# Bias network of a deformable attention: second-layer relus divided by query half instead of by key

**Trace summary.** The page is one execution under the profiler, slowest core; times in us unless marked ns, Lnnn a source line. Parts: engine busy times, 40 slices in busy tenths (PEclk is TensorE's granted clock), DMA queues, the critical chain, the costliest instruction groups (busy, mean ns, idle before and its releaser), DMA issues. The chain is left out here.

```text
span 3328.4 us, 51742 instructions
## 1 busy us (share of the span) xinstructions
PE 3258.4 (98%) x19002; PEld 2064.8 (62%) x19002; DVE 2517.7 (76%) x3112; ACT 2145.0 (64%) x2837; POOL 846.2 (25%) x776
## 2 busy tenths in 40 slices
PE   6999999999999999999999999999999999999999
PEld 3555555555555555555555555555488887877787
DVE  6788888888888888888888888888533346665665
ACT  5777777777777777777777777777222223662564
POOL 1222222222222222222222222222201122442333
PEclk8999999999999999999999999999999999999999
DMA  2000000000000000000000000000100001212110
GB/s 85 5 2 1 2 1 2 2 1 2 1 2 2 1 2 1 2 2 1 2 1 2 2 1 2 1 1 1 59 30 25 25 1 26 52 27 64 26 43 35
DMA packets 33543, 45.14 MB, mean 14 GB/s; under 512 B 12320, under 2 KB 25120, under 8 KB 32160
## 3 DMA queue, kind: packets, MB, share of 16 engines
q1 hardware_dynamic: 33312, 42.00, 4.4%
HBM read 24.82 MB, written 4.59 MB: 9 GB/s over the span
## 5 line engine op out<-in xcount | busy, mean ns | idle before, releaser
L779 DVE SCALAR_TENSOR_TENSOR h1l<-p,h1h 128x1024 fp32r<-128x1024 f32 x1024 | 1205.0, 1218 | 293.8 <-ACT h1h L708 293.8
L708 ACT ACTIVATE h1h<-p 128x1024 fp32r<-128x1024 f32 x1024 | 995.2, 1023 | 488.5 <-PE p L614 488.3
L855 POOL TENSOR_TENSOR xr<-col_x,col_y 128x512 bf16<-128x512 bf16 x512 | 533.9, 1043 | 1601.3 <-PE p L614 1531.9
L626 PE MATMUL ring<-h1h,w2h 128*128 128x512 f32 x2048 | 861.9, 421 | 0.5 <-ACT h L714 0.5
L628 PE MATMUL ring<-h1h,w2l 128*128 128x512 f32 x2048 | 801.5, 391 | 0.0
L627 PE MATMUL ring<-h1l,w2h 128*128 128x512 f32 x2048 | 800.9, 391 | 0.0
L787 DVE TENSOR_SCALAR h<-ring,small 128x512 f32<-128x512 f32 x1024 | 718.0, 742 | 27.8 <-PE ring L628 27.8
L714 ACT ACTIVATE h<-ring,small 128x512 f32<-128x512 f32 x1024 | 704.4, 689 | 21.0 <-PE ring L628 18.0
L626 PEld LDWEIGHTS ring<-h1h,w2h 128*128 128x128 f32 x2048 | 384.1, 188 | 493.4 <-issue 428.3
L638 PE MATMUL sim<-h,small 128*32 128x512 f32 x4096 | 545.5, 605 | 0.0
L628 PEld LDWEIGHTS ring<-h1h,w2l 128*128 128x128 f32 x2048 | 384.9, 188 | 88.5
(11 more groups left out here) (246 smaller groups left out, 2882.4 us busy)
## 6 DMA issues: line engine op xcount, KB each, us to landing
raw<-in_w SPq DMA_DIRECT2D x16, 512.0 KB, 4.4
xs<-in_x SPq DMA_DIRECT2D x4, 1024.0 KB, 9.0
ao<-in_qkw SPq DMA_DIRECT2D x16, 256.0 KB, 4.6
qhl_r<-qlo SPq DMA_DIRECT2D x16, 256.0 KB, 4.0
xbh<-xbh SPq DMA_DIRECT2D x16, 256.0 KB, 4.3
kll<-kll SPq DMA_DIRECT2D x16, 256.0 KB, 4.9
out<-xs SPq DMA_DIRECT2D x16, 256.0 KB, 2.0
ow<-in_ow SPq DMA_DIRECT2D x1, 1024.0 KB, 13.9
```

Source lines behind the costliest of these rows:

```text
L626: nc.tensor.matmul(o, w2h[:, :], h1h[:, u, cols], start=True, stop=False)
L708: nc.scalar.activation(h1h[:, 2 * (s % 2) + jb, :], p1[:, jb, :], ACT.Relu).then_inc(hi_done, 1)
L779: nc.vector.scalar_tensor_tensor(out=h1l[:, u, :], in0=p1[:, jb, :], scalar=0.0, in1=h1h[:, u, :].bitcast(fp32), op0=ALU.max, op1=ALU.subt ...
L855: nc.gpsimd.tensor_tensor(xr[:, s % 2, :, :], col_x[:, r % 2, m, :][:, None, :].to_broadcast([P, HH // 2, WW]), col_y[:, r % 2, m, :][:, : ...
```

**Old kernel.**

| what | before |
|---|---|
| time, median of 3 runs | 3333.32 us (3332.74 to 3334.37) |
| the profiled execution: own time, span | 3330.23 us, 3328.4 us |
| TensorE matmuls, busy | 3258.4 us, 98% of the span |
| VectorE, ScalarE, GpSimd busy | 76%, 64%, 25% |
| mean granted clock of TensorE | 0.994 |
| relu of the second layer on ScalarE (L714), 1024 times | mean 689 ns |
| the same on VectorE (L787), 1024 times | mean 742 ns |
| TensorE idle ahead of the groups of the second layer (L626), whole kernel | 0.5 us |
| first matmul of a plain step to that of the next | 4.26 us (1000.76 to 1005.02) |
| from the start of a group's last matmul to the relu behind it | 0.43 us (1001.33 to 1001.76) |

**Computes.**

```python
pos = grid_q[:, :, None, :] - grid_kv[:, None, :, :]
bias = jnp.sign(pos) * jnp.log1p(jnp.abs(pos))
bias = jax.nn.relu(bias @ cpb_w1 + cpb_b1)      # 2 -> 128
bias = jax.nn.relu(bias @ cpb_w2 + cpb_b2)      # 128 -> 128: the relu that the change divides anew
bias = (bias @ cpb_w3 + cpb_b3).reshape(b, GROUPS, H * W, Hd * Wd)
sim = jnp.einsum('bhid,bhjd->bhij', qh, kh) + bias
attn = jax.nn.softmax(sim, axis=-1)
out = jnp.einsum('bhij,bhjd->bhid', attn, vh)
```

**Change tried.** ScalarE now takes the first half of the queries of both keys, the groups (0,0) and (1,0), and VectorE the second half, the groups (0,1) and (1,1). Before, ScalarE had the two groups of the first key and VectorE the two of the second. Instructions, their number and their sizes are the same; the waits follow the new division.

```diff
                         if before[0] == "half":
                             _, s, jb, ih = before
-                            pe.wait_ge(relu_a if jb == 0 else relu_b, 2 * s + ih + 1)
+                            pe.wait_ge(relu_a if ih == 0 else relu_b, 2 * s + jb + 1)
...
# ScalarE
-                    def relu(s, ih):
-                        act.wait_ge(l2_done, 4 * s + ih + 1)
+                    def relu(s, jb):
+                        act.wait_ge(l2_done, 4 * s + 2 * jb + 1)
                         if s >= 2:
                             act.wait_ge(l3_done, s - 1)
-                        nc.scalar.activation(h2[:, s % 2, 0, ih, :], bank("half", s, 0, ih), ACT.Relu, bias=sm("cpb_b2")
+                        nc.scalar.activation(h2[:, s % 2, jb, 0, :], bank("half", s, jb, 0), ACT.Relu, bias=sm("cpb_b2")
                                              ).then_inc(relu_a, 1)
...
-                        for ih in range(2):
-                            relu(s, ih)
+                        for jb in range(2):
+                            relu(s, jb)
...
# VectorE
-                    def relu(s, ih):
-                        dve.wait_ge(l2_done, 4 * s + 2 + ih + 1)
+                    def relu(s, jb):
+                        dve.wait_ge(l2_done, 4 * s + 2 * jb + 2)
                         if s >= 2:
                             dve.wait_ge(l3_done, s - 1)
-                        nc.vector.tensor_scalar(h2[:, s % 2, 1, ih, :], bank("half", s, 1, ih), sm("cpb_b2"), 0.0, ALU.add,
+                        nc.vector.tensor_scalar(h2[:, s % 2, jb, 1, :], bank("half", s, jb, 1), sm("cpb_b2"), 0.0, ALU.add,
                                                 ALU.max).then_inc(relu_b, 1)
...
-                        for ih in range(2):
-                            relu(s, ih)
+                        for jb in range(2):
+                            relu(s, jb)
```

**After the run.** New time over old: 1.005, so close to no change.

The changed kernel takes 3349.0 us (median of 4 runs, 3347.69 to 3351.16), against 3333.85 us for the kernel before beside it: ratio 1.005, 95% interval 1.0038 to 1.0062. It is slower by 15 us. The profiled execution after took 3347.69 us, with a span of 3345.8 us; before it was 3328.4 us, so the two traces differ by 17.4 us. That is 2.3 us more than the medians differ, because the profiled execution before lay 3.6 us under the median of its runs and the one after 1.3 us.

The account below looks back on a forecast made before the run. The prediction took TensorE to bound the bias network, its matmuls busy 98% of the span. Waits of 0.55 + 0.7 = 1.25 us in each of 15 units, less a little for drains, add 18 us: 3351.5 us, range 3343 to 3357.

Parts of the forecast that it names:

- TensorE is the bound: Whole bias network: TensorE's matmuls are busy 98% of the span, and relus hold its groups up by 0.5 us in all.
- a plain step costs the same: Plain steps, 4.26 us of back-to-back matmuls: no relu that ends later has a waiter without slack, so no added wait.
- The wait of the seed: Step 1: the copy of `sim` follows ScalarE's second relu, now needing the third group; the seed waits 0.5 to 0.6 us.
- The wait in the step of the transposes back (step 9): Step 9: the fourth group waits for VectorE's relu of the second group, which stands behind `lo`; about 0.7 us.
- No wait in the step of the first transposes (step 2): Step 2: the seed ahead of it gives VectorE time, so no wait was expected.
- none lost or won at the value product (step 10): Step 10: the value product still waits for VectorE's first relu, at the same time as before.
- The way to "not slower": Value product's 0.34 us wait vanishes, both new waits are absorbed: 15 times 0.34 us saved, 3328 us; chance of faster 0.05.
- The sum: Steps 1 and 9: 0.55 + 0.7 = 1.25 us in each of 15 units, less a little for drains, 18 us.

**Why the prediction was right.**

The main cause of the slowdown is two waits of TensorE, once each in 15 of the 16 units, and both come from the order of work within another engine. In step 1 ScalarE's copy of `sim` stands behind a relu that now waits for the third group of matmuls, and TensorE's `seed`, which starts the next unit's logits in `sim`, waits for the copy: 0.42 us each time, 6.3 us in all. In step 9 the fourth group needs a PSUM bank that VectorE now reads out, and VectorE is still busy with `lo`, the first layer's rounding: 0.72 us each time, 10.85 us in all. With both removed and the division by query half left in 497 of 512 steps, the kernel took 3331.56 us against 3333.02 us before (ratio 0.9997, interval 0.9987 to 1.0006).

- **That TensorE is the bound, and that a plain step costs the same: right but for one step.** The prediction said that in a plain step no relu that ends later has a waiter without slack. A plain step took 4.27 us before and after. VectorE's first relu, though it comes behind `lo`, ends 3.2 us after the step's first matmul, and its bank is needed again at 4.27 us, three groups later. ScalarE lost nothing by waiting for the third group: its idle time moved from ahead of `hi` (the first layer's relu) to ahead of its second relu. The exception, which the prediction did not look for, is the one step after ScalarE's first `exp`: a table load of 1.28 us behind the later relu made TensorE wait 0.86 us where it had been 0.18, and the step took 5.51 instead of 4.82 us.
- **The wait of the seed: right in cause, too large in size.** The prediction put the copy of `sim` behind a relu that now starts with the third group's end, and gave 0.5 to 0.6 us; it was 0.42 us. The seed was forecast at 3.85 us after the step's first matmul (1081.5 less 1077.65) and came at 3.69 (1088.92 less 1085.23). Half of the difference is the copy, which started 0.08 us sooner than forecast: it followed the relu's start by 0.58 us, where 0.65 was assumed. The other half is the release: the seed started 0.05 us after the copy's end, not 0.13. With the copy alone moved between the two relus, that step took 5.28 us again, as before, and the kernel 3343.26 us. ScalarE had 0.69 us idle right there, with the data of the copy ready, and did not use it. The Trainium skill's page "PSUM — Partial Sum Buffer", section "Engine vs sequencer instructions", says that the queues of ScalarE and VectorE are strict first-in, first-out; this trace agrees, with those 0.69 us.
- **The wait in the step of the transposes back (step 9): right in cause; that the size fits is partly luck.** The prediction said that the fourth group has to wait for VectorE's relu, which stands behind `lo`, about 0.7 us: its start was to move by 0.72 us, from 1115.93 to 1116.65. (Its printed terms, 1115.8 + 0.74 + 0.14, make 1116.68.) The group started only 0.63 us later against the third than before, 0.06 us after the relu's end where 0.14 was assumed. But its first matmul was followed by the second at 0.33 us instead of 0.24, which the prediction did not have, so the step lost 0.72 us after all. With VectorE's relu put between its two `lo` in that step alone, the fourth group no longer waited, the step took 5.05 instead of 5.47 us and the kernel 3343.7 us; the rest went into a wait for the later `lo`. With that step divided by key again, it took 4.75 us, as before, and the kernel 3338.6 us.
- **No wait in the step of the first transposes (step 2), and none lost or won at the value product (step 10): right.** Those steps changed by 0.02 and -0.04 us. In step 2 the 1.0 us of the seed ahead of it lets VectorE finish `lo` in time: it had been idle for 0.47 us when its relu of the second group could start. The way to "not slower" that the prediction named, in which the value product's wait goes away, did not happen: it still waits for VectorE's first relu, which starts when `lo` ends in either division.
- **The sum: right, a little too large.** It was 1.25 us per unit, 18.75 us, set at 18 us for what drains would have cost anyway. No row shows such a drain; what came off was 0.7 us at the value product. The trace gives 0.42 + 0.72 + 0.02 - 0.04 = 1.12 us for these steps, 16.7 us over 15 units, and 17.4 us with the step of the table load and all others. The median times differ by 15 us, 3349.0 against a forecast of 3351.5 us.

**What to carry to other kernels.**

When work is divided anew between two engines, first look for the few steps in which a small task is queued behind the work that moves; a plain step with slack tells nothing of them. For every waiter ask which engine now releases it, and what that engine does just before; here a relu handed to the engine that is busy with something longer cost 0.72 us in each such step, and an instruction ready to run cost 0.42 us because it stood behind one that was not. The second was mended in full by order alone, by putting the copy between the two relus (5.28 us, as before). The first was not: with the relu put between the two `lo` the step took 5.05 us and not 4.75, because the `lo` behind it then came late; leaving that one step in the old division mended it in full. And look at what happens only once: a table load behind the later relu cost 0.7 us in a single step that looked plain.

**What the runs showed of the hardware that was not expected.**

- After a wait, a group of matmuls also starts more slowly. After the wait for VectorE's relu the second matmul followed the first at 0.33 us (1124.57 to 1124.90), before the change at 0.24 us (1115.93 to 1116.17). The wait as such is not what the slow starts have in common: the first group of every plain step shows 0.33 us too (1000.76 to 1001.09), without one. What they share is that the weight load of the first matmul starts together with it (1124.56; 1000.76), while in the undisturbed stream it started 0.19 us ahead (1115.74 for 1115.93). That the load is the reason is not shown. The seed, whose load started together with it in both kernels (1080.93, 1088.92), showed no such loss: 1.01 us from its start to that of the third layer, with and without a wait.
- The time from the end of a read-out to the start of the matmul that waited for it was 0.05 us behind ScalarE's copy (1088.87 to 1088.92), 0.06 us behind VectorE's relu (1124.51 to 1124.57), 0.11 to 0.14 us ahead of the value product, and 0.13 us behind a late `lo` (1124.77 to 1124.90, with VectorE's relu put between its two `lo`).
